# Weight transfers at the beginning of three stages of a two-layer model: issuer, order and place of the waits

## The diff under test

In `ttt_prepare` 18 of 36 weight transfers are issued by the scalar engine, the store of the position table moves up between the sync engine's 8th and 9th, and GpSimd waits for weights only before its first use. In `ttt_finish` the first inputs go ahead of the weights, 17 of the 33 weights are issued by scalar, and each engine waits where it first uses them. In `mamba` the first input goes first, 6 weights are issued by scalar, and the weights' semaphore is split in two: early (10) and late (6). The lists of transfers are the same but for the order of the first two of `mamba` (gate, then convolution).

```diff
@@ ttt_prepare
         @block.sync
-            for dst, src in loads:
+            for dst, src in loads[0:8]:
                 sp.dma_start(dst, src).then_inc(weights_in, 16)
             sp.wait_ge(pt_ready, 1 + CREDIT)
             sp.dma_start(s.pt.rearrange("(k p) d -> p k d", p=LOG_POS), pt[:, :, :]).then_inc(pt_stored, 16)
+            for dst, src in loads[8:18]:
+                sp.dma_start(dst, src).then_inc(weights_in, 16)
         @block.gpsimd
             pool.wait_ge(pt_stored, 16 + CREDIT)
-            pool.wait_ge(weights_in, 36 * 16 + CREDIT)
             def biased(g):
+                if isinstance(g, int) and g == 0:
+                    pool.wait_ge(weights_in, 36 * 16 + CREDIT)
         @block.scalar
+            for dst, src in loads[18:36]:
+                act.dma_start(dst, src).then_inc(weights_in, 16)
@@ ttt_finish
         @block.sync
-            for dst, src in loads:
-                sp.dma_start(dst, src).then_inc(weights_in, 16)
-            for r in range(2):
-                load_mq(At(0, r, 0))
+            load_mq(At(0, 0, 0))
             load_qz(At(0, 0, 0))
+            for dst, src in loads[0:8]:
+                sp.dma_start(dst, src).then_inc(weights_in, 16)
+            load_mq(At(0, 1, 0))
+            for dst, src in loads[8:16]:
+                sp.dma_start(dst, src).then_inc(weights_in, 16)
         @block.scalar
-            act.wait_ge(weights_in, 16 * (W3) + CREDIT)
+            for dst, src in loads[16:W3]:
+                act.dma_start(dst, src).then_inc(weights_in, 16)
                 if two.here:
+                    if two.g == 0:
+                        act.wait_ge(weights_in, 16 * W3 + CREDIT)
         @block.vector
-            dve.wait_ge(weights_in, 16 * (W3) + CREDIT)
                     dve.wait_ge(scaled, one.g + 1 + CREDIT)
+                    if one.g == 0:
+                        dve.wait_ge(weights_in, 16 * W3 + CREDIT)
         @block.tensor
-            pe.wait_ge(weights_in, 16 * (W3) + CREDIT)
                 if two.here:
+                    if two.g == 0:
+                        pe.wait_ge(weights_in, 16 * W3 + CREDIT)
@@ mamba: early = gate1, conv_w, 5 of conv_b, 3 of norm_w; late = 6 of D
         @block.sync
-            for dst, src in loads:
-                sp.dma_start(dst, src).then_inc(weights_in, 16)
-            for g in range(2):
-                load_xt(Group(0, g))
+            load_xt(Group(0, 0))
+            for dst, src in early[6:]:
+                sp.dma_start(dst, src).then_inc(early_in, 16)
+            load_xt(Group(0, 1))
             for j in range(GB):
                 load_row(j, j)
+            for dst, src in late:
+                sp.dma_start(dst, src).then_inc(late_in, 16)
         @block.scalar
-            act.wait_ge(weights_in, 16 * (2 + NCT + NZ + NH) + CREDIT)
+            for dst, src in early[0:6]:
+                act.dma_start(dst, src).then_inc(early_in, 16)
+            act.wait_ge(early_in, 16 * len(early) + CREDIT)
             nc.scalar.activation(g1[:, :], g1[:, :], ACT.Tanh, scale=0.5).then_inc(gate_tanh, 1)
-            act.wait_ge(tuned, 4 + CREDIT)
             def past(w, k):
+                if isinstance(w.g, int) and w.g == 0:
+                    act.wait_ge(late_in, 16 * len(late) + CREDIT)
         @block.vector
-            dve.wait_ge(weights_in, 16 * (2 + NCT + NZ + NH) + CREDIT)
             nc.vector.memset(pad[:, :, :, 0:DCONV - 1], 0.0)
...
+            dve.wait_ge(early_in, 16 * len(early) + CREDIT)
         @block.tensor
-            pe.wait_ge(weights_in, 16 * (2 + NCT + NZ + NH) + CREDIT)
-            pe.wait_ge(tuned, 4 + CREDIT)
             def finish(b):
+                if isinstance(b.n, int) and b.n == 0:
+                    pe.wait_ge(tuned, 4 + CREDIT)
```

More of the change, by code:

```diff
@@ L148, in old @@
             return not isinstance(n, int) or n >= 2
+        flat = lambda v: v.rearrange("h e -> (h e)")
+        loads = [
+            (gam_tok[:, :], rows(a.L0_tok_gamma, 128)), (bet_tok[:, :], rows(a.L0_tok_beta, 128)),
+            (gam[:, :], rows(flat(a.L0_attn_ttt_g), 128)),
+            (brow[:, 0:D], rows(a.L0_attn_b1.rearrange("h o e -> (h o e)"), 128)), (brow[:, D:2 * D], rows(flat(a.L0_attn_ttt_b), 128)),
+            (brow[:, 2 * D:NB], rows(a.L0_attn_lr_b, 128)), (brq[:, 0:D], rows(flat(a.L0_attn_ttt_b), 128)), (bup[:, :], rows(a.L0_attn_b_up, 128)),
+            (w1[:, :, :], a.L0_attn_W1.rearrange("h d e -> d h e")),
+            (wd0[:, 0:D], a.L0_attn_W_down[0:DL, :]), (wd0[:, D:256], a.L0_attn_W_down[0:DL, DL:D]),
+            (wd1[0:DH, 0:DL], a.L0_attn_W_down[DL:D, 0:DL]),
+            (wd1[DH:128, 128:D], a.L0_attn_W_down[DL:D, DL:D]), (wd1[DH:128, D:256], a.L0_attn_W_down[DL:D, DL:D]),
+            (bd0[:, :], a.L0_attn_b_down[0:DL, None]), (bd1[0:DH, :], a.L0_attn_b_down[DL:D, None]), (bd1[DH:128, :], a.L0_attn_b_down[DL:D, None]),
+            (wa0[:, 0:D], a.L0_attn_Wq[0:DL, :]), (wab1[0:DH, 0:D], a.L0_attn_Wq[DL:D, :]),
+            (wb0[:, D:2 * D], a.L0_attn_Wv[0:DL, :]), (wab1[DH:128, D:2 * D], a.L0_attn_Wv[DL:D, :]),
+            (wb0[:, 2 * D:NB], a.L0_attn_lr_w[0:DL, :]), (wab1[DH:128, 2 * D:NB], a.L0_attn_lr_w[DL:D, :]),
+            (wkq1[0:DH, 0:128], a.L0_attn_Wk[DL:D, 0:128]), (wkq1[DH:128, 128:256], a.L0_attn_Wq[DL:D, 0:128]),
+        ]
+        for k, w in enumerate((a.L0_attn_Wk, a.L0_attn_Wq)):
+            loads += [(wkq0[:, 128 * k:128 * (k + 1)], w[0:DL, 0:128]),
+                      (wkq0[:, 256 + HD * k:256 + HD * (k + 1)], w[0:DL, 128:D]), (wkq1[0:DH, 256 + HD * k:256 + HD * (k + 1)], w[DL:D, 128:D]),
+                      (raw0[:, k, :], w[0:DL, :]), (raw1[0:DH, k, :], w[DL:D, :])]
+        loads.append((raw1[DH:128, 0, :], a.L0_attn_Wk[DL:D, :]))
+        assert len(loads) == 36
         @block.sync
@@ L1088, in ttt_finish @@
         of_bank = lambda bank, x: bank[x][:, 0:2 * D].rearrange("t (b d) -> t b d", b=2)
+        flat = lambda v: v.rearrange("h e -> (h e)")
+        loads = [(gam[:, :], rows(flat(a.L0_attn_ttt_g), T))]
+        for k, at, lo, n in PARTS:
+            to, of = slice(at, at + n), slice(lo, lo + n)
+            loads += [(wo[to, k, :], a.L0_attn_Wo[of, :]), (wu[to, k, :], a.L0_attn_W_up[of, :]),
+                      (wr[to, k, 0:NE], a.L0_ffn_router_w[of, :]), (wr[to, k, NE:NX], a.L0_ffn_sg_w[of, :])]
+            for x, (gn, bn) in enumerate(((a.L0_attn_post_g, a.L0_attn_post_b), (a.L0_attn_norm_g, a.L0_attn_norm_b))):
+                loads += [(pg[to, x, k:k + 1], gn[of, None]), (pb[to, x, k:k + 1], bn[of, None])]
+        assert len(loads) == W3
         @block.sync
         def _(sp):
[L1092 to L1100, removed]
-            for dst, src in loads:
-                sp.dma_start(dst, src).then_inc(weights_in, 16)
             def load_mq(w):
@@ L2237, in mamba @@
         cb_at = y_bk[:, DI:DI + T]
-        weights_in, tuned, gate_tanh, half_set = sem("weights_in"), sem("tuned"), sem("gate_tanh"), sem("half_set")
+        early_in, late_in, tuned, gate_tanh, half_set = sem("early_in"), sem("late_in"), sem("tuned"), sem("gate_tanh"), sem("half_set")
         xt_in, h_in, h_stored = ([sem(f"{n}_{p}") for p in range(2)] for n in ("xt_in", "h_in", "h_stored"))
@@ L2283, in after @@
                 eng.wait_ge(sem_, n + CREDIT)
+        early = [(g1[:, :], rows(a.L1_attn_gate1, T)), (cw[:, :, :], a.L1_attn_conv_w.rearrange("(k p) w -> p k w", p=128))]
+        for dst, src in ((cb, a.L1_attn_conv_b), (nw, a.L1_attn_norm_w)):
+            early += [(dst[:, k:k + 1], src[128 * k:128 * (k + 1), None]) for k in range(dst.shape[1])]
+        late = [(dd[h_ * HP % 128:h_ * HP % 128 + HP, h_ * HP // 128:h_ * HP // 128 + 1], rows(a.L1_attn_D[h_:h_ + 1], HP)) for h_ in range(NH)]
+        assert len(early) == 2 + NCT + NZ and len(late) == NH
         @block.sync
         def _(sp):
[L2287 to L2293, removed]
-            for dst, src in loads:
-                sp.dma_start(dst, src).then_inc(weights_in, 16)
             def load_xt(w):
```

## The computation

```python
h = tok_table[x] + pos_table[x] + type_table[ids]; h = ln(h) * gamma + beta
# L0 attention: a state W, updated token by token
a = silu(ln(h) @ W_down + b_down); q, k, v = a @ Wq, a @ Wk, a @ Wv
eta = sigmoid(a @ lr_w + lr_b) / hd
def step(carry, ins): ...               # Zq = q @ Wn + bn; out = q + ln(Zq) * ttt_g + ttt_b
t = ln(ys) * post_g + post_b
h = h + (ln(t @ Wo) * norm_g + norm_b) @ W_up + b_up
h = h + moe(ln(h))                      # router_w, sg_w, 8 experts and a shared one
# L1 attention: Mamba-2
z, xBC, dt = split(ln(h) @ in_proj_w.T)
xBC = silu(conv1d(xBC, conv_w) + conv_b)
y = scan(xBC, dt) + x * D
y = rms(y * silu(z)) * norm_w
h = h + sigmoid(gate1) * (y @ out_proj_w.T)
h = h + tree_ffn(ln(h))
```

## Where the time went without the edit

| | before |
|---|---|
| time, median of 3 runs | 5175.47 us |
| profiled execution: its own time | 5176.46 us |
| profiled execution: span | 5174.4 us |
| busy: PE, DVE, ACT, POOL | 3921.4, 3297.7, 2440.4, 1882.2 us |
| p_bup, a weight of the first stage: issue to landing | 7.5 us |
| p_xi, an input of the first stage: issue to landing | 2.3 us |
| p_mq, 768 KB: median issue to landing | 4.6 us |
| p_qz, 768 KB: median issue to landing | 6.3 us |

### Its profile

One profiled execution on the slowest core, in us unless ns is written; L12 is line 12 of the kernel. 1 busy time (PEld: TensorE's weight loads), 2 busy tenths in 40 slices (PEclk: granted clock), 3 DMA queues, 4 the chain that ended last, 5 costly groups with the idle time before them and its releaser, 6 DMA issues. The chain is left out here.

```text
span 5174.4 us, 94435 instructions
## 1 busy us (share of the span) xinstructions
PE 3921.4 (76%) x28446; PEld 2377.1 (46%) x28447; DVE 3297.7 (64%) x9273; ACT 2440.4 (47%) x7205; POOL 1882.2 (36%) x1787
## 2 busy tenths in 40 slices
PE   5999994343233224998499999999997779999966
PEld 2444442333233223777255455555554235555543
DVE  4777776888787684886322233333444479999966
ACT  2555554555454452776011144442111567777755
POOL 4555540111111111443377000003563137777751
PEclk9999996555555565999699999999998789999977
DMA  3555554444554434674433233333554533333334
GB/s 110 190 185 194 190 184 113 90 90 97 97 107 85 84 77 127 198 219 149 139 127 126 72 90 91 91 91 100 142 143 142 149 105 113 117 114 115 119 107 135
DMA packets 677605, 648.81 MB, mean 125 GB/s; under 512 B 135048, under 2 KB 627928, under 8 KB 675288
## 3 DMA queue, kind: packets, MB, share of 16 engines
q1 hardware_dynamic: 640472, 569.84, 38.5%
q0 software_dynamic: 36864, 75.55, 5.4%
HBM read 346.55 MB, written 286.06 MB: 122 GB/s over the span
## 5 line engine op out<-in xcount | busy, mean ns | idle before, releaser
L826 PE MATMUL p_bank<-ttt_hist,p_mkc 4*16 4x64 f32 (+14 forms) x11520 | 364.1, 291 | 725.1 <-DMA ttt_hist<-p_gout 711.0
L826 PEld LDWEIGHTS p_bank<-ttt_hist,p_mkc 4*16 4x16 f32 (+14 forms) x11520 | 356.6, 126 | 732.7 <-DMA ttt_hist<-p_gout 664.7
L1662 POOL DMA_INDIRECT ttt_hist<-s_ys,moe_idx x256 | 245.7, 960 | 854.3 <-DMA s_ys<-ttt_hist 698.3
L759 POOL TENSOR_TENSOR p_rstd<-p_varb,p_half 128x3 f32<-128x3 f32 x128 | 155.7, 1217 | 986.7 <-ACT p_varb L772 986.7
L1721 DVE TENSOR_TENSOR p_hid<-p_sil,p_bank 128x512 f32<-128x512 f32 x192 | 132.1, 688 | 588.8 <-PE p_bank L1818 556.3
L1673 ACT ACTIVATE p_sil<-p_bank 128x512 f32<-128x512 f32 x192 | 114.6, 597 | 743.6 <-PE p_bank L1809 743.6
L2498 DVE SCALAR_TENSOR_TENSOR p_u<-p_pad,p_cw,p_u 128x512 f32<-128x512 f32 x480 | 372.0, 796 | 14.9 <-ACT p_u L2395 11.3
L1784 DVE COPY ttt_hist<-p_bank 128x384 f32<-128x384 f32 x136 | 75.9, 558 | 383.2 <-PE p_bank L1835 383.2
L1818 PEld LDWEIGHTS p_bank<-p_wdn,p_hid 128*128 128x128 f32 x1536 | 244.4, 189 | 142.5 <-issue 120.5
L1818 PE MATMUL p_bank<-p_wdn,p_hid 128*128 128x192 f32 x1536 | 299.9, 339 | 0.0
L2572 PE MATMUL p_bank<-p_xt,layer_wi 128*128 128x512 f32 x512 | 254.6, 621 | 57.8 <-ACT p_u L2395 37.3
(11 more groups left out here) (429 smaller groups left out, 11041.8 us busy)
## 6 DMA issues: line engine op xcount, KB each, us to landing
p_row<-s_da SPq DMA_DIRECT2D x128, 384.0 KB, 3.6
p_h<-s_h SPq DMA_DIRECT2D x96, 384.0 KB, 3.8
s_h<-p_h SPq DMA_DIRECT2D x96, 384.0 KB, 2.9
s_xs<-p_zeros SPq DMA_DIRECT2D x16, 1632.0 KB, 13.4
ttt_hist<-s_xs SPq DMA_DIRECT2D x136, 192.0 KB, 2.4
s_ys<-ttt_hist SPq DMA_DIRECT2D x136, 192.0 KB, 2.0
s_zc<-p_zc SPq DMA_DIRECT2D x128, 192.0 KB, 1.9
s_qz<-p_qz SPq DMA_DIRECT2D x128, 192.0 KB, 2.0
```

The source lines that it names most:

```text
L826: last = nc.tensor.matmul(bk[o + kk // 2][32 * r:32 * r + C, col:col + HD], mkc[0:k, q, b, h * C:(h + 1) * C], hist[0:k, q * CB + b, h * H ...
L1662: nc.gpsimd.indirect_dma_start(out=found[i % 2][:, (2 * x + k) * GB + j, :], out_offset=None, in_=s.ys, in_offset=at(k, b)).then_inc(fetch ...
```

## Forecast, written ahead of the run

It took three stage beginnings, where every compute engine idles until the first transfers land, as worth their full time: 5175.5 - 17.5 - 9 - 5 = 5144. It predicted 5145 us, 8 times in 10 between 5133 and 5160.

## On the chip

Run time went down by 0.57%.

| | before | after |
|---|---|---|
| time, median of 6 runs | 5175.99 us (5161.56 to 5184.61) | 5144.11 us (5140.44 to 5149.0) |
| ratio, 95% interval | | 0.9943, 0.993 to 0.9956 |
| profiled execution: span | 5174.4 us | 5143.4 us |
| busy PE, DVE, ACT, POOL | 3921.4, 3297.7, 2440.4, 1882.2 us | 3924.1, 3295.2, 2440.4, 1876.6 us |
| granted TensorE clock, mean | 0.845 | 0.846 |

The engines are as busy as before. The 31 us between the two spans are time in which they waited.

The account below looks back on a forecast made before the run.

Parts of the forecast that it names:

- Finish, forecast 17.5 us: Start of the finish stage: with the input before 33 weights, first matmul near 1975 instead of 1993.3; gain about 17.5 us.
- The weights were forecast to be in time: Finish stage: weights issued by sync and scalar in by about 1983, before the scale multiply some 12 us after the first matmul.
- Mamba, forecast 9 us: Start of mamba: inputs first, matmul near 4164, ten early weights landed by 4165 under it; gain about 9 us.
- Prepare, forecast 5 us with a start at 24 to 26: Start of prepare: two issuers end near 20 us, vector work starts at 24 to 26 instead of 30.0; gain about 5 us.
- The rest is landing, as forecast: Prepare stage: first transfers already queue, 7.5 us to land, so sharing the DMA engines gives back some of the issuing gain.
- The sum: Whole kernel: 5175.5 us less 17.5 (finish), 9 (mamba) and 5 (prepare) gives 5144 us.
- The danger that the forecast named: Changed stages: inputs competing with scalar's small transfers land late, TensorE stays longer at 1.2 GHz, all 31 us lost: 5176.

## Looking back

### Why the prediction was right

The forecast was 5145 us, 31 us less, and 5144.11 was measured. The main cause is the one that the forecast named: the first chain of each of three stages starts earlier, because the input's transfer no longer queues behind the weights (finish, mamba) or because the weights are issued by two engines (prepare). The first work that needs a weight moved by 16.3, 7.6 and 5.4 us, 29.3 in all, and the time fell by 29.5 by the ratio (22.8 to 36.2). With the finish stage changed alone 22 us came off (13 to 30), with the other two alone 13 (8 to 18).

- Finish, forecast 17.5 us: right as a start, 16.2 at the first matmul. It was to start 4.9 us after the stage's first issue and took 6.9, with the input now in flight beside the weights of two issuers; with inputs first and one issuer it took 6.2. The weights were forecast to be in time, and the multiply, 19.0 us after the stage's first issue, did not wait, though the last weight landed near 16.7 us and not at 13. The stage, however, became 25.5 us shorter in the trace, and 20.9 shorter against another execution of the same old code. That term was mis-sized by 3 to 8 us: the forecast had the clock only as a danger, and in this stage it moved the other way. Between 32 and 64 us after the stage's start the granted clock was 0.76 of 2.4 GHz, before 0.50. The gain beyond the start lies in the first groups: from the first to the ninth scale multiply it took 103.5 us instead of 112.6, and from there on the same 294.5. With unused matmuls added to the first three turns and no transfer moved, the clock rose early too and that stretch took 101.2 us instead of 106.7 to 112.6. That points to the clock but does not prove it: the same run was only 6 us faster as a whole (0 to 11), its stage took 507.1 us where the unchanged one took 505.7 to 510.3, and how much of the extra 5 to 9 us is the clock's stays open.
- Mamba, forecast 9 us: 8.7 at the first matmul and 7.6 at the first tap. Here the clock costs most of the 1.1 us between: four matmuls took 2.08 us at 1.2 GHz instead of 1.13. The stage is 6.9 us shorter. Order and second issuer were not tried apart in this stage.
- Prepare, forecast 5 us with a start at 24 to 26: the start is 24.6 and the stage 7.3 us shorter. It took 800.5 and 799.4 us in the two executions with this change and 806.1 to 808.1 in six of the old code; the gain of up to 3 us beyond the start was not traced. It is the step where, by the order of issues, the second issuer does the work; no run changed it alone. The last weight was issued by 21.3 us instead of 28.3, 7 us sooner, and the first work gained 5.4. The rest is landing, as forecast: from that last issue's end to the first work it took 3.4 us instead of 1.7, with transfers of two queues in flight. The Trainium skill, in "DMA: Bandwidth & Descriptors", section "Issuing engines are not separate DMA queues", says that transfers started by several engines share the same 16 DMA engines and that a second issuer saves only the time of issuing. The traces agree: this beginning was bound by issuing, and in the finish stage each weight landed 4.1 to 6.7 us after issue where the 96 KB ones of p_wo took 2.5 before. The section also calls the time of issuing usually small beside the transfer. Here it was not: one engine issued the finish stage's 33 weights in 18.2 us, and each landed 1.7 to 3.0 us after its issue.
- The sum is closer than its terms. The changed stages gave 39.7 us in the trace, 8 more than forecast, and unchanged stages gave 8.7 back: the steps of mamba took 186.3 us instead of 179.6. Over eight kernels with the same code there it took 179.6 to 179.7 us in three and 185.0 to 186.3 in five, the longer time also where nothing but 60 unused transposes was added, so it does not come from moving transfers. Whether it belongs to a kernel or to an execution was not shown. The hit to one microsecond is luck; a gain of some 30 us by this mechanism is not.
- The danger that the forecast named, competing transfers and a clock that stays low taking all 31 us back, cost 2.0 us at the first matmul of the finish stage and 1.1 in mamba.

In the traces neither half of the finish stage's change does what both do. With inputs first but one issuer the first matmul moved 17 us, the second group 8.5 and the time 7 (2 to 12): the vector engine then waited 4.66 us for the last weight and 3.78 for the second input behind it. With two issuers but weights first, the multiply moved 7.9 us and the stage took 501.8 us, where it takes 484.6 to 484.8 with both. The times are less clear: two issuers alone took off 16 us (11 to 21), twice what the trace accounts for, and that difference stays open.

### What to carry to other kernels

At the beginning of a stage write down for each transfer when it is issued and when its first reader could start, and sort by the second. What was put back must still land in time: the move here was worth 16 us since the second issuer brought the weights in some 2 us before their reader, and with one issuer half of it was lost in two new waits. Judge such a change by the second or third group of the pipeline, not by the first matmul, and compare the stages that it doesn't touch, to see how much of a difference is chance.

### What was not expected of the hardware

One queue issued the finish stage's 33 small transfers at 0.55 us each, most in 0.43 to 0.60. Two queues side by side were a little slower each, and still far faster together: the 17 of scalar took 11.5 us, 0.67 each. With a start 16 us earlier TensorE's clock left 1.2 GHz one stretch of 32 us sooner there. Sixty transposes in 8.8 us did not hold it across the 15 us without matmuls that followed: it was back at 0.50 before the first real matmul. A stage whose code nobody touched took either 179.6 or about 185 us from one kernel to the next.
